# A three-layer feature-interaction kernel: first-layer chunks in rounded passes, transfers waited for slot by slot

## The chip, the cores and the metric

The kernel runs on one core of a Trainium2 chip. The number that counts is the device time of one launch in microseconds (us); the median of several runs stands for a kernel. Inside the core, TensorE (PE) multiplies matrices into PSUM banks, VectorE (DVE), ScalarE (ACT) and GpSimd (POOL) work elementwise, and SyncE (SP) here does nothing but issue DMA transfers.

## The reference, cut to what matters

```python
e = stack([tbl_f[ids[:, f]] for f in range(39)], axis=1)    # (1024, 39, 16)
x0 = xk = e
for W in (f0, f1, f2):            # (39*39, 128), (128*39, 128), (128*39, 128)
    z = einsum('bfd,bgd->bfgd', x0, xk).reshape(b, 39 * g, 16)
    xk = einsum('bpd,pm->bmd', z, W)
    outs.append(xk)
z = sum(concatenate(outs, axis=1), axis=-1)                  # (1024, 384)
h = relu(concatenate([z, dense_ctx], axis=1) @ W_top1 + b_top1)
h = relu(h @ W_top2 + b_top2)
y = h @ W_top3
```

Each layer multiplies the 39 embedding fields with what the layer before made, and mixes all the products by a weight matrix. The first layer's products are symmetric, so 780 different pairs of fields are left of 1521.

## The kernel before

**Tiles, groups, slots, units.** The 1024 examples are worked on in 8 tiles of 128 examples (2048 columns of example and embedding dimension). A tile has 4 groups of 512 columns, 32 groups in all (n = 4t + g). A group has 4 slots of 128 columns (j = 0 to 3, called A, B, C, D below), and each slot has 10 units (u = 0 to 9, four fields each, the last three). The loop over tiles is unrolled for tile 0 and tile 7, and is a device loop for tiles 1 to 6.

**The second layer** is most of the work. For a unit PE makes three matmuls over one PSUM bank of a ring of five: high weights by high x1 (L909), low weights by high x1 (L910), high weights by low x1 (L913). A value is split so: the high half is the value rounded to the reduced type fp32r, the low half is what is left, and three products of halves give the precision. A unit's bank is then scaled by the embeddings x0r and thereby emptied: by ACT for units 0, 1, 3, 4, 6, 7 and 9 (L613, four instructions), by DVE for units 2, 5 and 8 (L757, one instruction). A unit can only start when the scaling of the unit five before has freed its bank. DVE sums the scaled products in two reductions a slot (L774).

**The first layer** of group n+1 is made during group n, as seven chunks of PE work between the units of the second layer; the table FIRST_LAYER_AT says after which unit of which slot a chunk goes. Its data come in steps. POOL gathers the embeddings (L457), SP stores them to memory (`store_group`, L334 to L341) and reads them back shifted against each other (`shift_group`, L296 and L299; the 36 rows of the last chunk in `rest_group`, L309). POOL multiplies (L469), which makes the products of pairs, in the order 0, 1, 2, 3, 4, 6, 5. Chunks 0, 2 and 4 are split by POOL into a high half (`high_pair`, L480) and a low half (`low_pair`, L486), and PE takes them in three rounded passes (L888 to L890). Chunks 1, 3 and 5 go to PE unsplit, as one matmul of full precision (L876). Chunk 6 (WHOLE) has 36 rows only; SP copies its halves above each other (`stack_group`, L375 and L378), and PE takes them in one pass (L881). When the sum is done, ACT makes the high half of x1 (L604) and DVE the low half (L737) and a sum over it (L744).

**The gram matrices** of the third layer are made by PE in each slot from `spread` (POOL, L498) and the second layer's result. The third layer's own 39 matmuls run once a tile, in the first group of the next tile, so a group with them is longer than the three others.

**What sets the order.** Every engine runs its own instructions in the order of the program, and waits on semaphores. SP issues all of its transfers on one queue, one group after the other: store, shift, stack, rest, then the four slots of x0r (`x0r_slots`, L388). `x0r_ready` is one count for all four slots of a group: ACT, DVE and POOL wait for it at j = 0, and so for all four transfers. At the start ACT issues the load of the third layer's weights W2 (L637, 2.5 MB) right after the first x1 (L604) and goes on to scale.

Of the kernel before, what the change touches and what calls it, by code (L numbers as in the profile page):

```python
# [52 lines left out]
SPLIT = -(-CHUNKS // SPLIT_EVERY)  # L53

# [56 lines left out]
def cin_tower(nc, ids, bases, tables, ident, block_mask, w0a, w0b, w1, w2, dense_t, wt1, wt1d, bt1, wt2, bt2, wt3, out):  # L111
    with ExitStack() as ctx:
# [22 lines left out]
        W0h = sb("W0h", [128, SPLIT, CROSS], F32R)  # L135
        W0l = sb("W0l", [128, SPLIT, CROSS], F32R)
        pairs_h = sb("pairs_h", [128, SPLIT, GROUP_COLS], F32R)
        pairs_l = sb("pairs_l", [128, SPLIT, GROUP_COLS], F32R)
        W0 = sb("W0", [128, CHUNKS, CROSS])
        eye = sb("eye", [128, 128])  # L140
        W2 = sb("W2", [128, FIELDS, CROSS])
        gram = sb("gram", [128, FIELDS + 1, TILE_B])
        x2 = sb("x2", [128, X2_RING, CROSS])
# [9 lines left out]
        with nc.sbuf_tensor("moved", [128, 2 * PLACES + 2, GROUP_COLS], F32) as moved:  # L153
# [9 lines left out]
        dense3 = sb("dense3", [DENSE3, 2, BATCH // 2], F32R)  # L163
        WT1d3 = pairs_h[0:DENSE3, 3, :]
        dense3_raw = sb("dense3_raw", [DENSE3, 2, BATCH // 2])
        WT1d3_raw = W0[0:DENSE3, 0:HID1 // CROSS, :].rearrange("p k m -> p (k m)")
# [16 lines left out]
                  + [(WT1d3_raw, WT1d3, WT1d3[low_weights, :], low_weights)]  # L183
                  + [(dense3_raw[:, 0, :], dense3[:, 0, :], dense3[low_context, 0, :], low_context)]

                  + [(WT2_raw[:, c, :], WT2h[:, c, :], WT2l[:, c, :], every) for c in range(2)]
                  + [(dense3_raw[:, 1, :], dense3[:, 1, :], dense3[low_context, 1, :], low_context)])
# [33 lines left out]
        x0r_in = [sem("x0r_in0"), sem("x0r_in1")]  # L221
# [3 lines left out]
        pairs_low = sem("pairs_low")  # L225
        w0_high = sem("w0_high")
# [45 lines left out]
        def x0r_ready(t, g):  # L272
# [44 lines left out]
        def _(sp):  # L317
# [4 lines left out]
            sp.dma_start(eye[:], ident).then_inc(weights_in, 16)  # L322
# [39 lines left out]
            def rest_group(t, g):  # L362

                n = t * GROUPS + g
                if isinstance(n, int) and n == 1:
                    sp.wait_ge(pairs_used, CHUNKS)
                else:
                    sp.wait_ge(pairs_low, (n - 1) * SPLIT)
                rest_dma(sp, g)

            def stack_group(t, g):
# [3 lines left out]
                sp.dma_start(pairs_h[REST:2 * REST, SPLIT - 1, :].bitcast(F32), pairs_h[0:REST, SPLIT - 1, :].bitcast(F32)  # L375
                             ).then_inc(stacked_in, 16)
                sp.wait_ge(pairs_low, n * SPLIT)
                sp.dma_start(pairs_h[2 * REST:3 * REST, SPLIT - 1, :].bitcast(F32), pairs_l[0:REST, SPLIT - 1, :].bitcast(F32)  # L378
                             ).then_inc(stacked_in, 16)

            def x0r_slots(t, g, slots):
# [4 lines left out]
                for j in slots:  # L386
# [4 lines left out]
                                 ).then_inc(x0r_in[g % 2], 16)  # L391

            def side_rows(t, g, left):

                stack_group(t, g)
                if left:
                    rest_group(*((t, g + 1) if g + 1 < GROUPS else (t + 1, 0)))
                x0r_slots(t, g, (1, 2, 3))

            def body(t, first, left):  # L400
                for g in range(GROUPS):
# [5 lines left out]
                    if not first:  # L407
                        sp.wait_ge(*x0r_ready(t - 1, g))
# [15 lines left out]
            for dst, src in ((WT1_raw[:], wt1), (WT1d3_raw, wt1d), (dense3_raw[:], dense_t),  # L424
# [9 lines left out]
        def _(pool):  # L434
# [37 lines left out]
            def pair_place_free(t, g, o):  # L472
                n = t * GROUPS + g
                pool.wait_ge(*product_made(n, o))
                if not (isinstance(n, int) and n < 2):
                    pool.wait_ge(pairs_used, (n - 1) * CHUNKS + o + 1)

            def high_pair(g, o):
                height, q = chunk_rows(o), o // SPLIT_EVERY
                pool.tensor_copy(pairs_h[0:height, q, :], product_parts(g, o)[1][0:height, :]).then_inc(pairs_high, 1)  # L480

            def low_pair(t, g, o):
                n = t * GROUPS + g
                height, q = chunk_rows(o), o // SPLIT_EVERY
                pool.wait_ge(pairs_high, (n - 1) * SPLIT + q + 1)
                pool.tensor_tensor(pairs_l[0:height, q, :], product_parts(g, o)[1][0:height, :],  # L486
                                   pairs_h[0:height, q, :].bitcast(F32), ALU.subtract).then_inc(pairs_low, 1)

            def make_spread(t, i):
                slot = t * SLOTS + i  # L490
                g, j = divmod(i, SLOTS_G)
                if j == 0:

                    pool.wait_ge(*x0r_ready(t, g))
# [9 lines left out]
            def split_high(numbers):  # L504
                for n in numbers:
# [5 lines left out]
                    elif n == 3:  # L511
                        pool.wait_ge(tower_in, 6 * 16)
                    elif n == 8:
# [68 lines left out]
        def _(act):  # L582
# [6 lines left out]
            nc.scalar.activation(W0h[:], W0[:, 0:CHUNKS:SPLIT_EVERY, :], ACT.Copy).then_inc(w0_high, 1)  # L589
# [8 lines left out]
            def high_x1(t, g):  # L598
# [5 lines left out]
                nc.scalar.activation(x1h[:, g % 2, :], x1_ps[:], ACT.Copy).then_inc(x1_high, 1)  # L604

# [29 lines left out]
            high_x1(0, 0)  # L635
            act.wait_ge(w1_low, UNITS)
            act.dma_start(W2[:], w2).then_inc(w1_in, 16)  # L637

            def body(t, first, left):
                for i in range(SLOTS):  # L640
                    g, j = divmod(i, SLOTS_G)
                    if j == 0:
                        act.wait_ge(*x0r_ready(t, g))
# [3 lines left out]
                    for u in SCALAR_UNITS:  # L647
# [6 lines left out]
                        if first and (i, u) == COPY_X0R_AT:  # L654
                            copy_x0r(1)
                        if HIGH_X1_AT == (j, u) and (g + 1 < GROUPS or left):
# [44 lines left out]
        def _(dve):  # L701

            dve.wait_ge(weights_in, 64)
            nc.vector.tensor_tensor(W0[:], w0_a, w0_b, ALU.add).then_inc(w0_summed, 1)
# [8 lines left out]
            nc.vector.tensor_tensor(W0l[:], W0[:, 0:CHUNKS:SPLIT_EVERY, :], W0h[:].bitcast(F32), ALU.subtract  # L713
                                    ).then_inc(w0_low, 1)
            dve.wait_ge(w0_low, 1)
            nc.vector.tensor_copy(W0h[0:REST, SPLIT - 1, :], W0l[0:REST, SPLIT - 1, :].bitcast(F32)).then_inc(w0_low, 1)
# [383 lines left out]
```

## Time and profile before

| what | us |
|---|---|
| median of 3 runs | 1277.37 |
| lowest and highest of them | 1276.92, 1278.8 |
| the profiled execution's own time | 1282.84 |
| its span, first to last instruction | 1281.0 |

The rows further down come from the profiled execution. Their times count from the start of its span. A row of a timeline gives the start, the duration, the engine, the line and operation, what was written and read, how many instructions the row joins, and in brackets the idle time before it with what ended it. Durations of matmuls are modelled with their pipelining, so the distance between two starts says more than a duration does. "SPq" is SP's issuing of a transfer, not the transfer. A tile takes 147.2 us in the device loop.

### The profile page before, as it was taken

What the parts mean: (1) busy time and instruction counts of PE and PEld (TensorE: products, weight loads), DVE (VectorE), ACT (ScalarE), POOL (GpSimd) and SP (SyncE); (2) the same over time, 40 slices, a digit from 0 to 9 for tenths busy, and PEclk for the clock granted to TensorE, in tenths of its full rate; (3) what the DMA queues carried; (4) which work ended last, traced back from release to release, by engine and by line L of the source; (5) the groups of instructions that cost most, each with busy time, mean ns of one, the idle gap of its engine ahead of it and who ended that gap; (6) DMA issues with size and microseconds to landing.
All of it is one profiled execution on the core that took longest, in us unless ns stands there. A gap on an engine that the chain in (4) does not pass through costs nothing. (4 is left out here: it accounts for less than half of the span.)

```text
span 1281.0 us, 21317 instructions
## 1 busy us (share of the span) xinstructions
PE 1239.7 (97%) x5566; PEld 976.2 (76%) x5566; DVE 1012.8 (79%) x770; ACT 1012.2 (79%) x3637; POOL 918.5 (72%) x962
## 2 busy tenths in 40 slices
PE   6899999999999999999999999999999999999989
PEld 6567767877777777877778777877778777877767
DVE  2477877789867988788887898688887888779992
ACT  1477977788778989788887988788887888789961
POOL 7599877788787887688786888778876887842200
PEclk9799999999999999999999999999999999999999
DMA  6625555555555555545655565555565555553100
GB/s 188 184 52 81 80 80 80 78 56 42 77 75 79 79 80 80 75 17 71 80 80 79 80 77 61 44 63 80 80 80 79 63 41 70 72 79 7 42 17 1
DMA packets 778823, 90.55 MB, mean 71 GB/s; under 512 B 750504, under 2 KB 757160, under 8 KB 778496
## 3 DMA queue, kind: packets, MB, share of 16 engines
q1 hardware_dynamic: 768190, 84.42, 49.1%
q0 software_dynamic: 10240, 2.58, 1.8%
q10 hardware_dynamic: 322, 2.82, 0.5%
q14 instruction: 52, 0.43, 0.1%
q8 instruction: 19, 0.31, 0.1%
HBM read 76.47 MB, written 8.72 MB: 67 GB/s over the span
## 5 line engine op out<-in xcount | busy, mean ns | idle before, releaser
L613 ACT ACTIVATE scaled<-ring,x0r 128x128 f32<-128x128 f32 x3456 | 963.5, 443 | 198.3 <-PE ring L913 171.9
L774 DVE TENSOR_REDUCE x<-scaled 128x64 f32<-128x2560 f32 x256 | 719.3, 2810 | 0.1
L909 PE MATMUL ring<-W1h,x1h 128*128 128x512 f32 (+1 forms) x1280 | 573.8, 448 | 19.7 <-DVE scaled L757 10.8
L913 PE MATMUL ring<-W1h,x1l 128*128 128x512 f32 (+1 forms) x1280 | 496.7, 388 | 0.0
L910 PE MATMUL ring<-W1l,x1h 128*128 128x512 f32 (+1 forms) x1280 | 496.1, 388 | 0.0
L757 DVE TENSOR_TENSOR scaled<-ring,x0r 128x512 f32<-128x512 f32 x384 | 263.5, 686 | 212.7 <-PE ring L913 202.0
L457 POOL DMA_INDIRECT emb<-in_tables,idx x320 | 309.4, 967 | 80.3 <-issue 79.0
L469 POOL TENSOR_TENSOR moved<-moved 128x512 f32<-128x512 f32 (+1 forms) x217 | 280.2, 1292 | 64.3 <-DMA moved<-rows 63.2
L909 PEld LDWEIGHTS ring<-W1h,x1h 128*128 128x128 f32 x1280 | 242.2, 189 | 110.1 <-DVE scaled L757 28.7
L910 PEld LDWEIGHTS ring<-W1l,x1h 128*128 128x128 f32 x1280 | 242.7, 190 | 59.1 <-issue 20.9
L913 PEld LDWEIGHTS ring<-W1h,x1l 128*128 128x128 f32 x1280 | 241.2, 188 | 50.8 <-DVE x1l L737 0.4
L498 POOL TENSOR_TENSOR spread<-x0r,mask 128x320 f32<-128x320 f32 x128 | 95.2, 743 | 112.9 <-PE gram_ps L922 72.6
L486 POOL TENSOR_TENSOR pairs_l<-moved,pairs_h 128x512 fp32r<-128x512 f32 x124 | 159.4, 1285 | 8.9 <-POOL moved L469 5.7
L876 PE MATMUL x_ps<-moved,W 128*128 128x512 f32 (+1 forms) x200 | 103.9, 606 | 0.4 <-DVE moved L729 0.4
L935 PEld LDWEIGHTS misc_ps<-gram,W 128*128 128x128 f32 x624 | 91.1, 190 | 14.0 <-issue 3.4
L935 PE MATMUL misc_ps<-gram,W 128*128 128x128 f32 x624 | 92.2, 274 | 0.0
L922 PE MATMUL gram_ps<-spread,x 128*128 128x320 f32 x256 | 90.4, 434 | 1.6 <-DVE x L774 1.1
L480 POOL CAST pairs_h<-moved 128x512 fp32r<-128x512 f32 x124 | 75.3, 607 | 0.2
L625 ACT ACTIVATE gram<-gram_ps 128x320 f32<-128x320 f32 x128 | 65.3, 510 | 8.2 <-PE gram_ps L922 8.2
L922 PEld LDWEIGHTS gram_ps<-spread,x 128*128 128x128 f32 x256 | 47.3, 188 | 15.6 <-issue 3.7
L876 PEld LDWEIGHTS x_ps<-moved,W 128*128 128x128 f32 (+1 forms) x200 | 38.3, 192 | 12.8 <-issue 3.7
L888 PE MATMUL x_ps<-pairs_h,W0h 128*128 128x512 f32 x93 | 38.7, 416 | 3.8 <-POOL pairs_l L486 3.8
(78 smaller groups left out, 407.5 us busy)
## 6 DMA issues: line engine op xcount, KB each, us to landing
moved<-rows SPq DMA_DIRECT2D x96, 512.0 KB, 5.2
moved<-rows SPq DMA_DIRECT2D x93, 78.0 KB
rows<-emb SPq DMA_DIRECT2D x96, 72.0 KB
emb<-in_tables,idx POOLq DMA_INDIRECT x320
moved<-rows SPq DMA_DIRECT2D x64, 40.0 KB
W<-in_w SPq DMA_DIRECT2D x1, 2496.0 KB, 9.9
W<-in_w ACTq DMA_DIRECT2D x1, 2496.0 KB, 10.7
x0r<-rows SPq DMA_DIRECT2D x120, 19.5 KB, 11.9
```

The lines of the kernel that those rows point to most:

```text
L457: pool.indirect_dma_start(emb[0:lanes, g % 2, i, :], None, tables, bass.IndirectOffsetOnAxis(ap=idx[0:lanes, g, i:i + 1], axis=0)).then_in ...
L469: pool.tensor_tensor(other[0:height, :], one[0:height, :], other[0:height, :], ALU.mult).then_inc(products_made, 1)
L486: pool.tensor_tensor(pairs_l[0:height, q, :], product_parts(g, o)[1][0:height, :], pairs_h[0:height, q, :].bitcast(F32), ALU.subtract).the ...
L613: last = nc.scalar.activation(scaled[:, i % 2, pair, :, j2], ring[u % RING][:, (f - a) * CROSS:(f - a + 1) * CROSS], ACT.Copy, scale=x0r[: ...
L757: nc.vector.tensor_tensor(scaled[:, i % 2, q:q + 2, :, :].rearrange("p q m j -> p q j m"), ring[u % RING][:].rearrange("p (q j m) -> p q j ...
L774: nc.vector.tensor_reduce(x2[:, i % X2_RING, cols], scaled[:, i % 2, :, cols, :].rearrange("p q m j -> p m q j"), AX.XY, ALU.add).then_inc ...
L876: mm = nc.tensor.matmul(x1_ps[:], W0[used, o, :], product_parts(g, o)[1][used, :], start=first, stop=last)
L909: nc.tensor.matmul(dst, x1h[:, g % 2, c], W1h[:, w], start=True, stop=False)
L910: nc.tensor.matmul(dst, x1h[:, g % 2, c], W1l[:, w], start=False, stop=False)
L913: nc.tensor.matmul(dst, x1l[:, g % 2, c], W1h[:, w], start=False, stop=True).then_inc(unit_made, 1)
L922: nc.tensor.matmul(gram_ps[:, 0:(FIELDS + 1) * SLOT_B], x2[:, i % X2_RING, :], spread[:, i % SPREAD_RING, :, :].rearrange("p f b -> p (f b)"),
L935: mm = nc.tensor.matmul(misc_ps[:, 0:TILE_B], W2[:, f, :], gram[:, f, :], start=(f == 0), stop=(f == FIELDS - 1))
```

## The change

1. **Odd chunks rounded.** Chunks 1, 3 and 5 of groups 1 to 31 also go to PE in three rounded passes. POOL makes their products as before; ACT makes the high half (`high_odd`), DVE the low half (`low_odd`), at places in their streams given by two tables. W0h and W0l hold all chunks.
2. **A ring for the halves.** The halves share four places and one for chunk 6 (`pair_place`). POOL's high half of chunk 4 must now wait until PE has used chunk 0 of the same group (`place_used`); the other chunks wait for a chunk of the group before, and ACT's chunk 5 waits for chunk 1 of the same group.
3. **Places on PE.** Chunks 5 and 6 go behind units 2 and 4 of slot C, where they went behind units 1 and 3.
4. **x0r slot by slot.** Each slot of x0r has its own semaphore; ACT, DVE and POOL wait for one slot at a time.
5. **SP's order.** Behind stack come x0r's slots 1 to 3, then rest; rest waits for the stack to have landed. The low half of chunk 6 is written in place of its product, and SP stacks it from there.
6. **Memory.** W0 and the identity share memory with gram, the tower's context with x1h and x1l; a wait in the tower's split follows from that.

```diff
-FIRST_LAYER_AT = ({4: 0, 7: 1}, {1: 2, 4: 3, 7: 4}, {1: 5, 3: 6}, {})
+FIRST_LAYER_AT = ({4: 0, 7: 1}, {1: 2, 4: 3, 7: 4}, {2: 5, 4: 6}, {})
+HIGH_ODD_AT = {(3, 3): 1, (0, 1): 3, (1, 6): 5}
+LOW_ODD_AT = {(3, 4): 1, (0, 4): 3, (1, 4): 5}
...
+        def pair_place(g, o):
+            return PAIR_RING if o == WHOLE else (WHOLE * (g % 2) + o) % PAIR_RING
+        def place_used(n, o):
+            if o == WHOLE:
+                return pairs_used, n * CHUNKS
+            if o >= PAIR_RING:
+                return pairs_used, n * CHUNKS + o - PAIR_RING + 1
+            return pairs_used, (n - 1) * CHUNKS + o + WHOLE - PAIR_RING + 1
...
-            return x0r_in[g % 2], (t * (GROUPS // 2) + g // 2) * SLOTS_G * 16
+            return x0r_in[g % 2][j], (t * (GROUPS // 2) + g // 2) * 16
...
-                    pool.wait_ge(pairs_used, (n - 1) * CHUNKS + o + 1)
+                if not (isinstance(n, int) and n < 2 and (o < PAIR_RING or o == WHOLE)):
+                    pool.wait_ge(*place_used(n, o))
...
+            def high_odd(t, g, o):
+                n = t * GROUPS + g
+                act.wait_ge(*product_made(n, o))
+                if not (isinstance(n, int) and n < 2 and o < PAIR_RING):
+                    act.wait_ge(*place_used(n, o))
+                nc.scalar.activation(pairs_h[:, pair_place(g, o), :], product_parts(g, o)[1], ACT.Copy
+                                     ).then_inc(odd_high, 1)
...
             high_x1(0, 0)
+            high_odd(0, 1, 1)
             act.wait_ge(w1_low, UNITS)
             act.dma_start(W2[:], w2).then_inc(w1_in, 16)
...
+            def low_odd(t, g, o):
+                n = t * GROUPS + g
+                dve.wait_ge(odd_high, (n - 1) * ODD + o // 2 + 1)
+                q = pair_place(g, o)
+                nc.vector.tensor_tensor(pairs_l[:, q, :], product_parts(g, o)[1], pairs_h[:, q, :].bitcast(F32),
+                                        ALU.subtract).then_inc(odd_low, 1)
...
-                if o % SPLIT_EVERY or isinstance(n, int) and n == 0:
+                if isinstance(n, int) and n == 0:
                     mm = nc.tensor.matmul(x1_ps[:], W0[used, o, :], product_parts(g, o)[1][used, :],
                                           start=first, stop=last)
...
-                    pe.wait_ge(pairs_low, (n - 1) * SPLIT + q + 1)
+                    if o % 2:
+                        pe.wait_ge(odd_low, (n - 1) * ODD + o // 2 + 1)
+                    else:
+                        pe.wait_ge(pairs_low, (n - 1) * SPLIT + o // SPLIT_EVERY + 1)
+                    nc.tensor.matmul(x1_ps[:], W0h[used, o, :], pairs_h[used, q, :], start=first, stop=False)
+                    nc.tensor.matmul(x1_ps[:], W0l[used, o, :], pairs_h[used, q, :], start=False, stop=False)
+                    mm = nc.tensor.matmul(x1_ps[:], W0h[used, o, :], pairs_l[used, q, :], start=False, stop=last)
```

On DVE, where slot D ends and the next group's slot A begins, in the device loop, this is the order before (S is where the sum over x1 goes; the rows that only set registers carry some of the waits):

```order
L757 TENSOR_TENSOR scaled<-ring3,x0r 128x2x2x128 [waits unit_made]
L744 ISA
L744 TENSOR_REDUCE S<-x1_ps 128x32
L754 REGISTER_ALU [waits x0r_in1]
L755 ISA [waits x2_summed]
L757 TENSOR_TENSOR scaled<-ring2,x0r 128x2x2x128 [waits unit_made]
```

And after the change:

```order
L796 TENSOR_TENSOR scaled<-ring3,x0r 128x2x2x128 [waits unit_made]
L783 ISA
L783 TENSOR_REDUCE S<-x1_ps 128x32
L774 ISA
L776 TENSOR_TENSOR pairs_l<-moved,pairs_h 128x512 [waits odd_high]
L839 ISA
L793 REGISTER_ALU [waits x0r_in0_0]
L794 ISA [waits x2_summed]
L796 TENSOR_TENSOR scaled<-ring2,x0r 128x2x2x128 [waits unit_made]
```

The low half of chunk 1 (`low_odd`, L776) now stands between the sum over x1 and the first scaling of slot A; two more such rows stand at the ends of slots A and B.

On SP, in the body of the device loop, behind the shift, this is one group before (pairs_h is where the stack is made, moved takes rest's rows):

```order
L375 DMA pairs_h<-pairs_h 36x512 [waits pairs_high]
L378 DMA pairs_h<-pairs_l 36x512 [waits pairs_low]
L309 DMA moved<-rows 16x1x512 [waits pairs_low]
L309 DMA moved<-rows 16x1x512
L309 DMA moved<-rows 20x1x512 x2
L387 REGISTER_ALU
L388 DMA x0r<-rows 128x39x1 [waits gram_made]
```

And after, from slot 3 of x0r on; the stack's two transfers and the slots 1 and 2 stand right ahead:

```order
L406 DMA x0r<-rows 128x39x1 [waits gram_made]
L386 ISA
L327 DMA moved<-rows 16x1x512 [waits stacked_in]
L327 DMA moved<-rows 16x1x512
L327 DMA moved<-rows 20x1x512 x2
L405 ISA
L406 DMA x0r<-rows 128x39x1 [waits gram_made]
```

The transfers of rest (L309, now L327) have gone from behind the stack to between slot 3 of one x0r and slot 0, and their wait is for the stack to have landed.

On ACT, at the start of the program, before (W2 are the third layer's weights):

```order
L594 ACTIVATE x0r<-misc_ps 128x4x39 [waits ones_set,x0r_turned]
L604 ACTIVATE x1h<-x1_ps 128x512 [waits pairs_used]
L637 DMA W2<-in_w2 128x4992 [waits w1_low]
L613 ACTIVATE scaled<-ring0,x0r 128x128 [waits unit_made,x0r_copied]
L613 ACTIVATE scaled<-ring0,x0r 128x128 x3
```

And after (L613 is now the copy of x0r, L640 the scaling):

```order
L613 ACTIVATE x0r<-misc_ps 128x4x39 [waits ones_set,x0r_turned]
L623 ACTIVATE x1h<-x1_ps 128x512 [waits pairs_used]
L630 ACTIVATE pairs_h<-moved 128x512 [waits products_made]
L665 DMA W2<-in_w2 128x4992 [waits w1_low]
L640 ACTIVATE scaled<-ring0,x0r 128x128 [waits unit_made,x0r_copied]
```

The high half of chunk 1 of group 1 (`high_odd`, L630), which waits for POOL's product, has come ahead of the load of W2 and of all scaling.

## Rows read from the trace of the kernel before

**Rows 1.** The page's first part: busy time, share of span, instructions.

```profile
PE 1239.7 (97%) x5566; PEld 976.2 (76%) x5566; DVE 1012.8 (79%) x770; ACT 1012.2 (79%) x3637; POOL 918.5 (72%) x962
```

**Rows 2.** Timeline of PE, slots A and B of a normal group (us).

```profile
736.83 1.02 PE L876 MATMUL x_ps<-moved,W 128*128 128x512 f32 x2
...
737.92 0.40 PE L910 MATMUL ring<-W1l,x1h 128*128 128x512 f32 x1
...
739.75 0.39 PE L888 MATMUL x_ps<-pairs_h,W0h 128*128 128x512 f32 x1
...
740.43 0.39 PE L909 MATMUL ring<-W1h,x1h 128*128 128x512 f32 x1
```

**Rows 3.** Timelines of PE, three starts of unit 3 in slot A.

```profile
612.81 0.50 PE L909 MATMUL ring<-W1h,x1h 128*128 128x512 f32 x1 [0.30 <-DVE scaled L757]
...
725.26 0.50 PE L909 MATMUL ring<-W1h,x1h 128*128 128x512 f32 x1 [0.27 <-DVE scaled L757]
...
759.34 0.39 PE L913 MATMUL ring<-W1h,x1l 128*128 128x512 f32 x1
760.02 0.50 PE L909 MATMUL ring<-W1h,x1h 128*128 128x512 f32 x1 [0.29 <-DVE scaled L757]
```

**Rows 4.** Timeline of DVE, slot C to the next slot A.

```profile
744.78 0.69 DVE L757 TENSOR_TENSOR scaled<-ring,x0r 128x512 f32<-128x512 f32 x1 [2.18 <-PE ring L913]
...
759.28 0.68 DVE L757 TENSOR_TENSOR scaled<-ring,x0r 128x512 f32<-128x512 f32 x1
759.88 0.68 DVE L744 TENSOR_REDUCE S<-x_ps 128x512 f32 x1
760.47 0.68 DVE L757 TENSOR_TENSOR scaled<-ring,x0r 128x512 f32<-128x512 f32 x1
```

**Rows 5.** Timeline of ACT, the same stretch.

```profile
749.65 0.62 ACT L604 ACTIVATE x1h<-x_ps 128x512 fp32r<-128x512 f32 x1
750.13 7.14 ACT L613 ACTIVATE scaled<-ring,x0r 128x128 f32<-128x128 f32 x27
```

**Rows 6.** Timeline of POOL, one group's round.

```profile
715.09 0.74 POOL L498 TENSOR_TENSOR spread<-x0r,mask 128x320 f32<-128x320 f32 x1 [0.41 <-POOL moved L469]
...
723.52 1.31 POOL L469 TENSOR_TENSOR moved<-moved 128x512 f32<-128x512 f32 x1
...
732.14 1.30 POOL L469 TENSOR_TENSOR moved<-moved 128x512 f32<-128x512 f32 x1 [1.74 <-DMA moved<-rows]
...
746.79 0.91 POOL L457 DMA_INDIRECT emb<-in_tables,idx  x1 [0.31 <-issue]
750.18 0.74 POOL L498 TENSOR_TENSOR spread<-x0r,mask 128x320 f32<-128x320 f32 x1 [1.15 <-DMA x0r<-rows]
```

**Rows 7.** Timeline of SP's issues, one group's round.

```profile
723.56 1.54 SPq L296 DMA_DIRECT2D moved<-rows  x4
...
730.96 16.95 SPq L388 DMA_DIRECT2D x0r<-rows  x4
750.48 5.57 SPq L334 DMA_DIRECT2D rows<-emb  x3
...
759.27 1.54 SPq L296 DMA_DIRECT2D moved<-rows  x4
```

**Rows 8.** Waits in the first tile (100 to 215 us): total, times, longest.

```profile
ACT scaled L613 <- DMA x0r<-rows: 11.8, 3, 4.0
```

**Rows 9.** Window 40 to 54: PE, PEld, DVE, ACT, POOL busy; clock; DMA share; GB/s.

```profile
40.00:54.00 14.00, 13.22 (x48) 9.68 (x47) 4.38 (x7) 9.95 (x37) 1.95 (x3) 0.88 0.89 322
```

**Rows 10.** Timelines of ACT and POOL at the start.

```profile
43.36 2.19 ACT L613 ACTIVATE scaled<-ring,x0r 128x128 f32<-128x128 f32 x8 [1.44 <-PE ring L913]
...
54.70 1.27 POOL L469 TENSOR_TENSOR moved<-moved 128x512 f32<-128x512 f32 x1 [12.14 <-DMA moved<-rows]
56.04 0.61 POOL L480 CAST pairs_h<-moved 128x512 fp32r<-128x512 f32 x1
...
57.95 2.50 POOL L469 TENSOR_TENSOR moved<-moved 128x512 f32<-128x512 f32 x2
```

**Rows 11.** Timelines of POOL and DVE in the last tile.

```profile
1227.94 1.18 POOL L498 TENSOR_TENSOR spread<-x0r,mask 128x320 f32<-128x320 f32 x1
...
1227.71 0.81 DVE L782 TENSOR_TENSOR pairs_h<-W,pairs_h 16x512 fp32r<-16x512 f32 x1
```

More of the change, by code:

```diff
@@ L53 @@
 SPLIT = -(-CHUNKS // SPLIT_EVERY)
+ODD = WHOLE // 2
+PAIR_RING = 4
 LANES = 4
@@ L220, in cin_tower @@
         x0r_copied = sem("x0r_copied")
-        x0r_in = [sem("x0r_in0"), sem("x0r_in1")]
+        x0r_in = [[sem(f"x0r_in{p}_{j}") for j in range(SLOTS_G)] for p in range(2)]
         first_products = sem("first_products")
@@ L225, in cin_tower @@
         pairs_low = sem("pairs_low")
+        odd_high = sem("odd_high")
+        odd_low = sem("odd_low")
         w0_high = sem("w0_high")
@@ L407, in body @@
                     if not first:
-                        sp.wait_ge(*x0r_ready(t - 1, g))
+                        for j in range(SLOTS_G):
+                            sp.wait_ge(*x0r_ready(t - 1, g, j))
                     store_group(t, g)
@@ L483, in low_pair @@
                 n = t * GROUPS + g
[L484 to L487, printed above, removed]
+                height, q = chunk_rows(o), pair_place(g, o)
+                product = product_parts(g, o)[1][0:height, :]
+                low = product.bitcast(F32R) if o == WHOLE else pairs_l[0:height, q, :]
+                pool.wait_ge(pairs_high, (n - 1) * SPLIT + o // SPLIT_EVERY + 1)
+                pool.tensor_tensor(low, product, pairs_h[0:height, q, :].bitcast(F32), ALU.subtract).then_inc(pairs_low, 1)
             def make_spread(t, i):
@@ L588, in _ @@
             act.wait_ge(w0_summed, 1)
-            nc.scalar.activation(W0h[:], W0[:, 0:CHUNKS:SPLIT_EVERY, :], ACT.Copy).then_inc(w0_high, 1)
+            nc.scalar.activation(W0h[:], W0, ACT.Copy).then_inc(w0_high, 1)
             def copy_x0r(g):
@@ L655, in body @@
                             copy_x0r(1)
+                        if (j, u) in HIGH_ODD_AT:
+                            o = HIGH_ODD_AT[j, u]
+                            go = g + 1 + (j == 3)
+                            if (go < GROUPS or left):
+                                high_odd(t + go // GROUPS, go % GROUPS, o)
                         if HIGH_X1_AT == (j, u) and (g + 1 < GROUPS or left):
@@ L794, in _ @@
             sum_x1(0, 0)
+            low_odd(0, 1, 1)
             def body(t, first, left):
@@ L814, in body @@
                                 sum_x1(t + (g + 1) // GROUPS, (g + 1) % GROUPS)
+                        if (j, step) in LOW_ODD_AT:
+                            go = g + 1 + (j == 3)
+                            if go < GROUPS or left:
+                                low_odd(t + go // GROUPS, go % GROUPS, LOW_ODD_AT[j, step])
                         if not left and (i, step) in SPLIT_LOW_AT:
@@ L880, in first_layer @@
                     pe.wait_ge(stacked_in, n * 2 * 16)
[L881 removed]
+                    mm = nc.tensor.matmul(x1_ps[:], W0h[0:3 * REST, WHOLE, :], pairs_h[0:3 * REST, PAIR_RING, :],
                                           start=first, stop=last)
                 else:
[L884 removed]
+                    q = pair_place(g, o)
                     if isinstance(n, int) and n == 1 and o == 0:
                         pe.wait_ge(w0_low, 2)
[L887 to L890 removed]
+                    if o % 2:
[5 more added lines that the diff above has]
+                    mm = nc.tensor.matmul(x1_ps[:], W0h[used, o, :], pairs_l[used, q, :], start=False, stop=last)
                 mm.then_inc(pairs_used, 1)
@@ L993, in hidden1 @@
                     pe.wait_ge(hid1_copied, k + 1)
-                nc.tensor.matmul(ring[k][:], WT1d3[:, rows], dense3[:, h, :], start=True, stop=False)
+                nc.tensor.matmul(ring[k][:], WT1d3[:, rows], dense3[h], start=True, stop=False)
                 for c in range(3):
```

66 lines of the change are left out of this document (29 added, 37 removed).

## Prediction

> **What bounds the kernel now.** I read the page's first part, then PE's timeline over one tile, and at each idle gap of PE the timeline of the engine named as its releaser. PE is busy 97% of the span, the others 72 to 79% [rows 1], so the time is PE's work plus PE's gaps. A tile lasts from 612.81 to 760.02, 147.2 us, and its last group, which has no third layer in it, from 725.26 to 760.02, 34.76 us [rows 3]; three such groups leave 147.2 − 3 × 34.76 = 42.9 us for the group with the third layer. The reader is to see in [rows 3] that all three starts of this unit have the same wait, for DVE's scaling: from 759.34 to 760.02 are 0.68 us, where a pass usually lasts 0.23 us (three of them 0.68, [rows 2]), so each group loses 0.45 us there. Why DVE is late shows in [rows 4]: it waited for PE at 744.78, then had no gap until the scaling at 759.28, which PE needs, ended. So 15.2 us of DVE's work stand against PE's stretch from 744.78 to 760.02, 15.24 us, and the rest of the group (725.26 to 744.78, 19.52 us) is PE's alone.
>
> **Rounded instead of full precision.** Chunk 1 starts at 736.83, and the second pass behind it at 737.92; less the 0.23 us of one pass that is 0.86 us. A rounded chunk takes from 739.75 to 740.43, 0.68 us [rows 2]. An odd chunk saves 0.18 us, three save 0.53 us per group, all on the path, since PE is the bound. Groups 1 to 31 have it: 31 × 0.53 = 16.4 us.
>
> **Chunk 5 and 6 one unit later.** Chunk 5 goes from behind unit 1 to behind unit 2 of slot C, that is from PE's own stretch into that which waits for DVE. The first stretch becomes 19.52 − 0.86 − 2 × 0.18 = 18.3 us. The second was 15.24 − 0.45 = 14.8 us of work and grows by 0.68 to 15.5, just over DVE's 15.2: the wait for DVE should be gone, and its 0.45 us with it. Together 33.8 us instead of 34.76.
>
> **The halves on ACT and DVE.** ACT's high half costs what x1h costs, 749.65 to 750.13, 0.48 us [rows 5]; three a group. The first stands in slot D, in a stretch in which ACT has no gap (27 instructions end to end behind 750.13) [rows 5], so it pushes ACT's later scalings by about 0.5 us, of which the five PSUM banks hide a part: between 0 and 0.5 us comes back as a wait of PE for ACT in slot A, and I take 0.25, the middle, as no row shows this place with one more instruction. DVE's low half costs what the sum over x1 costs, 759.88 to 760.47, 0.59 us [rows 4]. The first stands behind the scaling that PE waits for, so it doesn't lengthen the 15.2 us; the other two stand at the ends of slots A and B, ahead of the gap of 2.18 us before 744.78 [rows 4], which covers 3 × 0.59 = 1.8 us only just. A normal group then takes 33.8 + 0.25 = 34.05 us, 0.7 less than before; the bounds are 0.48 (ACT's whole 0.5 us on the path) and 0.98 (nothing). For the group with the third layer I count PE's 0.53 alone, as its PE stretches are 8 us longer and no wait for DVE need stand in them. A tile in the loop: 3 × 0.7 + 0.53 = 2.63 us, bounds 2.0 and 3.5.
>
> **DVE beside POOL.** The low half reads two operands from SBUF. The nearest rows are in the last tile: there DVE's subtraction with two such operands, at 1227.71, took 0.81 us, and POOL's spread that started at 1227.94 beside it took 1.18 us where the others take 0.74 [rows 11, 6]. So each may cost the other up to 0.44 us: 3 × 0.44 = 1.3 us more for POOL per group, and up to 1.29 us for DVE where POOL's instruction came first (the length of its multiplications) [rows 6]. I take POOL's cost, which its waits of 1.74 and 1.15 us per round [rows 6] cover. The Trainium skill, in "SBUF — State Buffer", section "Who interferes with whom", says that a DVE instruction with two SBUF inputs contends with GpSimd instructions that read SBUF, and that the one issued first holds the shared ports while the other blocks for the whole of it. The pair of rows agrees (0.44 us longer). By that rule POOL could lose up to 0.6 us three times, and the forecast would stay unless POOL has no time left, which is the slower rival below.
>
> **POOL's new wait.** The high half of chunk 4 now waits until PE has used chunk 0 of the same group, behind unit 4 of slot A. POOL's round from its spread at 715.09 to its last gather at 746.79 takes 32.6 us with a wait of 1.74 in it, and chunk 5's product, the last, ends 9.7 us into it (723.52 + 1.31) [rows 6]. Queued behind POOL's wait are its split of chunks 4 and 6, product 5 and all gathers. ACT wants product 5 behind unit 6 of slot B, 1.2 slots later. A slot is 34.76 / 4 = 8.7 us, and A and B hold five of the seven chunks and are some 0.7 us longer, so that is an estimate of 11.4 us: 1.7 us to spare. I cost the wait at nothing, covered by this; if the cover is gone, PE stalls by what is missing.
>
> **SP's order.** Shift is issued at 723.56 and again at 759.27, 35.7 us apart; x0r's four issues alone take 16.95 us [rows 7]. With the new order, x0r's slots go ahead of rest and behind the stack, which waits for POOL, now some 13 us later against PE. I put the queue's own work at 35.5 us, the round of 35.7 less a little for waits, since it has no long pause in it: 142 us a tile against a tile of 144.6, 98%. I take it as just covered, and this is the weakest point; the price if not is the second rival. The wait for single slots of x0r removes a wait of ACT in the first tile, three times and 11.8 us in all [rows 8]; PE's five banks hide a part of it, so what PE lost lies between 0 and 11.8 us, and I put it at half, 6 us.
>
> **The start.** ACT's scaling begins at 43.36 before, and POOL makes the first product of group 1 at 54.70 only, behind a wait of 12.14 us for the shift [rows 10], while the DMA engines were 89% busy with W2 [rows 9]. After the change ACT first waits for product 1, the first of the pair at 57.95 [rows 10], that is to 59.2 us if nothing else changed, 16 us later. But W2 is now loaded behind it, so the shift should land earlier: W2's 2.5 MB at 322 GB/s [rows 9] are 7.8 us, hence product 1 at some 52 us and ACT 9 to 10 us late. PE runs dry after five banks and stands still meanwhile; part comes back, since before PE waited for chunks of group 1 anyway. I take +1.5 to +6 us, against the first tile's gains of 4 × 0.53 = 2.1 us for chunks and up to 6 for x0r: zero, with −4 and +5 as ends.
>
> **Sum.** Six tiles × 2.63 = 15.8; the last tile has three groups of chunks to make, one of them beside the third layer: 2 × 0.7 + 0.53 = 1.9; the first tile and the start 0. That is 17.7 us off the profiled execution's 1282.84 (span 1281.0), 1265.1; the median of the runs stands 5.47 us below the profiled execution, so 1259.7, say **1260**. The bounds: 2.0 and 3.5 a tile give 1264 and 1254; with the first tile's ends 1249 to 1269.
>
> **Rivals.**
> (a) *The queue is the bound.* SP's round of 35.5 us replaces PE's 34.05 in normal groups, and the third-layer group wins back only part; 145.5 to 147 us a tile instead of 144.6: 1277.4 − 6 × 1.7 to 0 = 1267 to 1277. For it: 35.7 us between the shifts, and x0r's landings for which POOL waits 1.15 us at 750.18 [rows 6, 7]. Against: the group of 42.9 us gives time back in each tile.
> (b) *Slower: POOL tied to PE.* The loop PE's chunk 0, POOL's split, product 5, ACT's and DVE's halves, PE's chunk 5 closes inside a group. If POOL's time grows by 1.3 us (three spreads or splits beside DVE's low halves, [rows 11]) and it waits once more for rest's rows, as it now waits 1.15 to 1.74 us a round for transfers [rows 6], its 2.5 to 3.0 us exceed the 1.7 to spare, and what exceeds comes on top in every round: 0.8 to 1.3 us, and up to 2.3 where the halves behind it on ACT and DVE are then late too. It decides from 1.7 us on, and the time is above before's from 0.8 us a group on: 23 normal groups × 0.8 to 2.3 is 18 to 53 us on 1260, 1278 to 1313.
> (c) *More.* The first tile wins the 6 us of x0r and loses nothing at the start, and ACT costs nothing: 1242 to 1250.
> (d) *DVE stays the bound* in normal groups, since each of its three low halves is on the path: only the third-layer groups win, 8 × 0.53 = 4 us: 1273. It is said for by the 15.2 against 15.5 us, against by the gap of 2.18 us.
>
> **How the numbers follow.** Two runs of this kernel differ by some 0.2%, 2.6 us, so "same" is 1275 to 1280. Forecast (1250 to 1269): 0.60. (a) 0.16, half of it beyond 1272 and a third of it "same". (b) 0.13. (c) 0.05. (d) 0.06. Faster: 0.60 + 0.11 + 0.05 + 0.05 = 0.81; same: 0.06; slower: 0.13. The range takes in (d), and nearly all of (a), and leaves (b) and most of (c) out: 1248 to 1276.
>
> **What would show it.** Right: in the normal groups of the loop slots A to D take 34.0 us, the bracket at unit 3 of slot A names no DVE any more; L934 to L936 take 0.68 us a chunk for all six; POOL shows a short wait for PE ahead of chunk 4's high half, and no wait of PE for odd_low or the stack. Wrong: PE waits ahead of chunk 5 or 6 (POOL late), shift issues spaced by more than 34.1 us with PE waiting for x0r (queue), waits of DVE's scaling at unit 3 that stay, or more than 6 us lost ahead of slot 4 of the first tile. The prediction fails as a whole if POOL's chain from chunk 0 to product 5 takes over 11.4 us.

## The result and the profile after

The changed kernel takes 1273.55 us (median of 6 runs, 1269.58 to 1275.57) against 1278.35 us before (6 runs): a ratio of 0.9951, with a 95% interval from 0.9937 to 0.9966. It is faster, by 0.5%, where 1.4% were forecast, and 1273.55 lies inside the range. 4.8 us were gained of 17.7.

The profiled execution after took 1269.58 us, the lowest of its runs, and the one before 1282.84 us, above all of its runs. So the two traces lie 13.3 us apart where the medians lie 4.8 apart. They tell where time went, stretch by stretch; how much, the medians tell.

The page's first part of the changed kernel, which answers to [rows 1]:

```profile
PE 1222.9 (96%) x5659; PEld 989.4 (78%) x5659; DVE 1093.6 (86%) x863; ACT 1045.5 (82%) x3730; POOL 931.1 (73%) x962
```

PE is busy for 16.8 us less, close to the 16.4 us of 31 × 0.53. DVE has 93 more instructions, the low halves; by their own row on the page they take 0.95 us each, where the prediction had 0.59.

PE's timeline of the changed kernel, first one chunk in three rounded passes, then one group from unit 3 of slot A to the next unit 3 (answering to [rows 2, 3]):

```profile
714.79 0.40 PE L955 MATMUL ring<-W1h,x1h 128*128 128x512 f32 x1
...
716.71 0.39 PE L934 MATMUL x_ps<-pairs_h,W0h 128*128 128x512 f32 x1
716.94 0.39 PE L935 MATMUL x_ps<-pairs_h,W0l 128*128 128x512 f32 x1
717.16 0.39 PE L936 MATMUL x_ps<-pairs_l,W0h 128*128 128x512 f32 x1
717.39 0.39 PE L955 MATMUL ring<-W1h,x1h 128*128 128x512 f32 x1
...
747.44 0.40 PE L959 MATMUL ring<-W1h,x1l 128*128 128x512 f32 x1
748.04 0.50 PE L955 MATMUL ring<-W1h,x1h 128*128 128x512 f32 x1 [0.20 <-ACT scaled L640]
...
748.86 0.40 PE L955 MATMUL ring<-W1h,x1h 128*128 128x512 f32 x1
```

A chunk takes 717.39 − 716.71 = 0.68 us. The group takes 748.86 − 714.79 = 34.07 us; the forecast had 34.05, and before it was 34.76. DVE's bracket at unit 3 is gone, and one unit earlier ScalarE's has come, 0.60 us from start to start instead of 0.23.

So the ordinary group is what it was said to be, and the loss lies elsewhere. This table has the lengths of slots, from PE's start of one slot's unit 3 to the next slot's, as read from its timelines:

| slot (of 128) | before | after | what it is |
|---|---|---|---|
| 72 | 9.64 | 9.28 | slot A of an ordinary group |
| 32, 48, 64, 80, 96 | 14.32, 9.62, 9.63, 9.62, 9.61 | 10.75, 10.92, 10.83, 11.55, 11.27 | slot A behind the loop's return |
| 28, 44, 60, 76, 92, 108 | 9.60 to 9.62 | 9.86 to 9.95 | slot A of a tile's last group |
| 0 | 7.53 | 17.85 | the first slot |
| 10 | 7.66 | 12.31 | slot C in the first tile |

Against 9.3 us, the five slots behind the loop's return lose 1.45, 1.62, 1.53, 2.25 and 1.97, 8.8 us together, and the six of the last groups some 3.5 us. 12.3 us in all: nearly what the forecast missed (13.5). This is the trace of the fastest of the runs; in three of the kernels below that keep the loop and SP's order (low half short, W2 first, old places) the five returns lose 10.7, 9.9 and 11.2 us.

**The loop's return.** ScalarE's timeline of the changed kernel where tile 3 begins:

```profile
487.86 2.20 ACT L640 ACTIVATE scaled<-ring,x0r 128x128 f32<-128x128 f32 x7
492.68 2.18 ACT L640 ACTIVATE scaled<-ring,x0r 128x128 f32<-128x128 f32 x8 [2.62 <-PE ring L959]
```

and of the kernel before at the same place:

```profile
497.52 2.21 ACT L613 ACTIVATE scaled<-ring,x0r 128x128 f32<-128x128 f32 x7
500.95 4.52 ACT L613 ACTIVATE scaled<-ring,x0r 128x128 f32<-128x128 f32 x17 [1.22 <-PE ring L913]
```

The 7 instructions end the tile, and behind them ScalarE branches back. The next one comes 4.8 us after the first of the 7 now, 3.4 us before. The bracket names PE's bank, but PE had ended that unit at 488.5. What was missing, by the reading argued here, is ScalarE's own code. The DMA view of the changed kernel, by queue (q1 carries SP's transfers, q14 blocks of code; packets, MB, share of 16 engines), from 487.8 to 490.4:

```profile
q1 hardware_dynamic: 1856, 0.03, 40.8%
q0 software_dynamic: 28, 0.01, 1.6%
```

and from 490.4 to 491.4:

```profile
q1 hardware_dynamic: 490, 0.04, 34.7%
q0 software_dynamic: 30, 0.01, 7.5%
q14 instruction: 1, 0.01, 2.1%
```

In the first stretch q1 carries 1856 packets in 0.03 MB (x0r's, turned element by element), and no code moves; the block of code moves in the second, and ScalarE goes on behind it. SP's issues of the changed kernel show what was on the way:

```profile
469.77 13.31 SPq L406 DMA_DIRECT2D x0r<-rows  x3
483.22 6.40 SPq L327 DMA_DIRECT2D moved<-rows  x4
489.75 0.37 SPq L406 DMA_DIRECT2D x0r<-rows  x1
```

x0r's last slots and rest stand there since the change. In the kernel before, from 498.8 to 499.4, the same return has the queues to itself, as the 528 packets of q1 from 498.0 to 498.8 have just ended:

```profile
q14 instruction: 1, 0.01, 5.8%
```

The profile doesn't say for which engine a block is, but the distances do. In the changed kernel the block starts 2.87 to 3.67 us behind the start of the last 7, and ScalarE goes on 1.77 to 1.80 us behind the block, at all five returns. In the kernel before, at returns 2 to 5, the block starts after 1.43 to 1.47 us and ScalarE goes on 1.92 to 2.26 us behind it. So it is the block that comes late, by 1.4 to 2.2 us.

**The low half beside POOL.** DVE's timeline of the changed kernel in a tile's last group:

```profile
455.12 0.68 DVE L783 TENSOR_REDUCE S<-x_ps 128x512 f32 x1
455.72 2.35 DVE L776 TENSOR_TENSOR pairs_l<-moved,pairs_h 128x512 fp32r<-128x512 f32 x1
457.99 0.68 DVE L796 TENSOR_TENSOR scaled<-ring,x0r 128x512 f32<-128x512 f32 x1
```

and POOL's beside it:

```profile
456.21 1.30 POOL L488 TENSOR_TENSOR moved<-moved 128x512 f32<-128x512 f32 x1
458.66 0.74 POOL L516 TENSOR_TENSOR spread<-x0r,mask 128x320 f32<-128x320 f32 x1 [1.15 <-PE x_ps L936]
```

The low half of chunk 1 lasts 2.35 us instead of 0.68, until 0.56 us behind the end of POOL's multiplication. This is the contention that the prediction weighed with the Trainium skill ("SBUF — State Buffer", "Who interferes with whom"): the one issued first holds the shared ports, the other blocks. In most places the trace agrees. Where POOL's multiplication, subtraction, cast or spread had started first and more than 0.15 us of it was left, DVE's low half ended some 0.55 us behind it (it lasted 1.74 us at 715.01, in slot A of the ordinary group). Where DVE's started first, POOL's got longer, as here, 1.81 us for 1.29:

```profile
1127.26 0.68 DVE L776 TENSOR_TENSOR pairs_l<-moved,pairs_h 128x512 fp32r<-128x512 f32 x1
```

```profile
1127.29 1.81 POOL L507 TENSOR_TENSOR moved<-moved,pairs_h 36x512 fp32r<-36x512 f32 x1
```

The six low halves in the last groups, 2.31 to 2.41 us, are the ones that cost time, and by recorded starts they don't fit: DVE's start is 0.45 to 0.54 us ahead of the multiplication's. In all six POOL was in a gather at that moment, with the multiplication right behind it:

```profile
455.28 0.92 POOL L476 DMA_INDIRECT emb<-in_tables,idx  x1 [0.31 <-issue]
```

A gather alone doesn't hold DVE up (the low half at 465.24 lasted 0.67 us beside one). Why DVE had to wait in these six stays open.

### The profile page after: what moved, and what is told of

Read it like the earlier page. It is cut to its first block and busy times, and to the rows that moved or that the text cites. A ratio compares the mean times of both kernels' runs of the same rounds, so it can differ in the third digit from the quotient of the medians.

```text
span 1267.8 us, 21957 instructions
## 1 busy us (share of the span) xinstructions
PE 1222.9 (96%) x5659; PEld 989.4 (78%) x5659; DVE 1093.6 (86%) x863; ACT 1045.5 (82%) x3730; POOL 931.1 (73%) x962
## 5 line engine op out<-in xcount | busy, mean ns | idle before, releaser
L640 ACT ACTIVATE scaled<-ring,x0r 128x128 f32<-128x128 f32 x3456 | 967.5, 489 | 137.3 <-PE ring L959 107.9
L955 PE MATMUL ring<-W1h,x1h 128*128 128x512 f32 (+1 forms) x1280 | 544.8, 426 | 25.9 <-ACT scaled L640 18.9
L476 POOL DMA_INDIRECT emb<-in_tables,idx x320 | 315.3, 985 | 80.2 <-issue 76.8
L507 POOL TENSOR_TENSOR pairs_l<-moved,pairs_h 128x512 fp32r<-128x512 f32 x93 | 120.1, 1292 | 4.5 <-POOL moved L488 3.8
L776 DVE TENSOR_TENSOR pairs_l<-moved,pairs_h 128x512 fp32r<-128x512 f32 x93 | 88.4, 951 | 9.2 <-ACT pairs_h L630 9.2
L630 ACT ACTIVATE pairs_h<-moved 128x512 fp32r<-128x512 f32 x93 | 71.1, 764 | 15.5 <-POOL moved L488 15.5
L652 ACT ACTIVATE gram<-gram_ps 128x320 f32<-128x320 f32 x128 | 69.2, 540 | 8.1 <-PE gram_ps L968 8.1
L934 PE MATMUL x_ps<-pairs_h,W0h 128*128 128x512 f32 x186 | 74.6, 401 | 0.1
L936 PE MATMUL x_ps<-pairs_l,W0h 128*128 128x512 f32 x186 | 72.7, 391 | 0.0
```

Of the source, the lines that this page charges most:

```text
L476: pool.indirect_dma_start(emb[0:lanes, g % 2, i, :], None, tables, bass.IndirectOffsetOnAxis(ap=idx[0:lanes, g, i:i + 1], axis=0)).then_in ...
L507: pool.tensor_tensor(low, product, pairs_h[0:height, q, :].bitcast(F32), ALU.subtract).then_inc(pairs_low, 1)
L640: last = nc.scalar.activation(scaled[:, i % 2, pair, :, j2], ring[u % RING][:, (f - a) * CROSS:(f - a + 1) * CROSS], ACT.Copy, scale=x0r[: ...
L955: nc.tensor.matmul(dst, x1h[:, g % 2, c], W1h[:, w], start=True, stop=False)
```

## The experiments

All times are medians, beside runs of the kernel before on the same chip (1278.4, 1279.0 and 1278.1 us in the three groups of runs).

**SP's order undone.**

```diff
-                x0r_slots(t, g, (1, 2, 3))
                 if left:
                     rest_group(*((t, g + 1) if g + 1 < GROUPS else (t + 1, 0)))
+                x0r_slots(t, g, (1, 2, 3))
```

> SP's order behind the stack is undone: rest, then x0r's slots 1 to 3. In the changed kernel ScalarE's first scaling comes 4.7 to 5.5 us after the branch at the end of each loop round (before: 2.8 to 3.2), and the code it waits for is moved at 490.9 us, just when x0r's small packets of 4 bytes end. Theory A (the code's transfer stands behind x0r's packets): x0r now ends some 2.5 us later, so ScalarE resumes 6.5 to 8 us after the branch, PE loses 2 us more in each of 5 rounds, and the time rises from 1273.5 to about 1280. Theory B (ScalarE's longer code itself is what takes longer to come): 4.8 us stay, and the time stays within 2 us of 1273.5.

1347.1 us, a ratio of 1.054 (1.050 to 1.058): far off both expectations. ScalarE resumed 4.5 to 5.4 us after the branch, so this run says nothing for theory A. What cost the time stands in its waits over one tile (526 to 682 us), SP's own last:

```profile
POOL moved L488 <- DMA moved<-rows: 17.3, 4, 6.2
...
PE x_ps L924 <- DMA pairs_h<-moved: 8.0, 2, 4.5
```

```profile
SPq L327 <- DMA pairs_h<-moved: 18.1, 4, 5.2
```

SP stands still four times a tile, up to 5.2 us, since rest waits until the stack has landed and nothing is issued in between; in the changed kernel x0r's slots 1 to 3 stand there, and SP has no such wait (490 to 637 us). SP's shifts are therefore 39 to 40 us apart. PE waits for chunk 6's stack twice in this tile, up to 4.5 us, and its passes behind the first such wait are 0.43 us apart instead of 0.23. The queue bounds the kernel here, as in the prediction's rival (a), but by a wait that rival (a) did not have. The run doesn't bring the old order back, in which rest waited for POOL's low half. It shows that rest's new wait needs x0r's slots in front of it.

**x0r's transfers made easy.**

```diff
-                                 rows[g, 0:FIELDS, j * ROWS:(j + 1) * ROWS].rearrange("f r -> r f"),
-                                 allow_slow_non_contiguous=True
+                                 bass.AP(tensor=rows.tensor, offset=rows[g, j:j + 1, :].offset,
+                                         ap=[[FIELDS, 128], [1, FIELDS]])
```

> x0r's four transfers of a group read 128 rows of 39 neighbouring elements instead of the transposed ones (same bytes, 128 packets of 156 bytes instead of 4992 of 4; x0r's values are then other ones). Theory A: nothing stands before the code any more, ScalarE resumes 2 to 3 us after the branch, the first slot of each loop tile takes 9.3 us instead of 10.8 to 11.6, and the time falls by 5 x 1.5 to 2.3 us, to 1262 to 1266. Theory B: 4.8 us stay, and the time stays at 1271 to 1274, as no engine waits for x0r inside the loop.

1256.8 us. ScalarE's code is the same, and its timeline at the return of tile 3 reads:

```profile
482.68 2.20 ACT L640 ACTIVATE scaled<-ring,x0r 128x128 f32<-128x128 f32 x7
485.37 2.18 ACT L640 ACTIVATE scaled<-ring,x0r 128x128 f32<-128x128 f32 x8 [0.50 <-PE ring L959]
```

2.7 us instead of 4.8 (2.65 to 2.94 at the five returns), ScalarE goes on 1.75 to 1.79 us behind the block as before, and the slots behind the return take 9.29 to 9.32 us. Theory A holds, and B falls: it is x0r's transfers, and what they hold up in the queue, not ScalarE's longer code. More than forecast was won, because PE's wait in slot 10 went too (7.56 us): that stack stood behind the same queue.

**The low half of chunk 1 made short.**

```diff
-                nc.vector.tensor_tensor(pairs_l[:, q, :], product_parts(g, o)[1], pairs_h[:, q, :].bitcast(F32),
-                                        ALU.subtract).then_inc(odd_low, 1)
+                cols = slice(0, 16) if o == 1 and not (isinstance(n, int) and n == 1) else slice(0, GROUP_COLS)
+                nc.vector.tensor_tensor(pairs_l[:, q, cols], product_parts(g, o)[1][:, cols],
+                                        pairs_h[:, q, cols].bitcast(F32), ALU.subtract).then_inc(odd_low, 1)
```

> VectorE's low half of chunk 1 is made for 16 of the 512 columns only (groups 2 to 31; the other columns keep what stood there). Theory C (this instruction, which takes 0.68 to 2.4 us beside GpSimd's work, stands on the path): it takes some 0.1 to 0.3 us, the first slot of each tile's last group takes 9.3 us instead of 9.87, 0.6 us in each of 7 tiles, and the time falls by 4 to 6 us to about 1268. Rival: PE's wait there is for ScalarE's own added work, and then the slot stays at 9.8 us and the time at 1272 to 1274. ScalarE's resuming 4.8 us after the branch stays in both.

1265.8 us, and slot A of the last groups takes 9.28 to 9.32 us: theory C holds for those slots, 3.5 us by the traces; 2.8 more come from slot 10 (9.52 instead of 12.31), which was not expected. The rest of the 7.7 us between the medians no slot shows; the two profiled executions lie only 3.6 us apart, as the returns lost more in this one. The short instruction takes 0.16 us where POOL is idle. DVE's and POOL's timelines of this run at a last group show what it takes beside POOL:

```profile
453.84 1.71 DVE L777 TENSOR_TENSOR pairs_l<-moved,pairs_h 128x16 fp32r<-128x16 f32 x1
```

```profile
454.20 1.30 POOL L488 TENSOR_TENSOR moved<-moved 128x512 f32<-128x512 f32 x1
```

Even 16 columns last until POOL is done (POOL was in a gather at 453.84 here too). A length of 1.71 us costs PE nothing (nor does 1.74 us in slot 72 of the changed kernel) and 2.35 us costs it 0.6, so DVE has room for some 1.7 us at this place.

**The loop written out**, in the changed kernel and in the kernel before (the same edit):

```diff
-            with eng.Fori(1, TILES - 1) as t:
+            for t in range(1, TILES - 1):
                 body(t, False, 1)
```

> The changed kernel with the loop over tiles 1 to 6 written out, so that no engine branches back. Theories A and B: the first slot of tiles 2 to 7 takes 9.3 us instead of 10.8 to 11.6 (tile 2 too), 9 to 10 us are won, and the time is 1263 to 1266, if code read straight on comes in time. If reading code straight on is what stalls, the slots get longer at irregular places and the time is 1273 or more.

1260.0 us (1257.2 to 1261.3), a ratio of 0.986 (0.983 to 0.989).

> The kernel before with the loop over tiles 1 to 6 written out. Theory A (the loop's return costs PE time only where x0r's packets stand before ScalarE's code): before, PE loses nothing at returns 2 to 5 and 4.7 us at the first, so the time falls by 0 to 5 us, to 1273 to 1278, and the change without the loop is worth 1260 minus that, 13 to 18 us, as the forecast's sum said (17.7). Rival: writing the loop out saves as much in both kernels (13 us), the time is 1264 to 1266, and the change itself is worth 4 to 6 us.

1277.3 us, 0.998 (0.996 to 1.000). Without the loop's return the change is worth 17.2 us by these medians, which come from two groups of runs; by each one's ratio to the kernel before it is 15.6, and by the two profiled executions 16.4. The forecast's sum had 17.7. PE's starts of unit 3 in two tiles' first slots of the unrolled changed kernel:

```profile
489.58 0.39 PE L955 MATMUL ring<-W1h,x1h 128*128 128x512 f32 x1
...
634.66 0.40 PE L955 MATMUL ring<-W1h,x1h 128*128 128x512 f32 x1
```

145.1 us a tile, where 144.6 were forecast and the changed kernel with its loop takes 146.7. The last groups' slots A are at 9.3 us too: with the code written out, the low halves there last 1.4 to 1.5 us (slots 28 and 44), inside DVE's room. So the loop written out takes away both losses but for 1.5 us: in the first slots of tiles 2 to 5 the low half lasts 1.90 to 2.16 us now, and those slots take 9.51 to 9.79.

**x0r slot by slot alone**, in the kernel before: a semaphore for each slot, and ACT, DVE, POOL and SP waiting by slot as in the change.

> The kernel before with one part of the change alone: a semaphore for each slot of x0r, and ACT, DVE, POOL waiting slot by slot. If that wait is what held the first tile, slots 8, 12 and 16 take 9.6 us instead of 12.2, 11.9 and 11.7, and the time falls by some 6 us to 1272. Rival: the slots of x0r then come late one by one, since SP's queue still takes some 36 us a group, and 0 to 3 us are won: 1275 to 1278.

1276.4 us, 0.998 (0.996 to 0.999): the rival's end. Slots 8, 12 and 16 fell to 9.6 us, but slots 6, 10 and 14 rose from 7.97, 7.66 and 7.66 to 9.55, 8.23 and 9.62. The waits of the first tile (100 to 215 us) now have this, and no x0r any more:

```profile
PE x_ps L878 <- DMA pairs_h<-pairs_l: 3.9, 3, 1.8
```

The queue's lateness moved from x0r to the stack.

**W2's load first again.**

```diff
-            high_odd(0, 1, 1)
             act.wait_ge(w1_low, UNITS)
             act.dma_start(W2[:], w2).then_inc(w1_in, 16)
+            high_odd(0, 1, 1)
```

> The changed kernel, with the load of W2 back ahead of ScalarE's first high half. As the forecast's part on the start has it, the shift lands 8 us later behind W2, product 1 is ready at some 59 instead of 51 us, and ScalarE starts 8 us later: +3 to +8 us, 1276 to 1281, as the part that PE can't win back. Rival: PE has to wait for group 1's chunks anyway, and the time stays within 2 us of 1273.5.

1276.5 us, 2.9 us more, at the edge of what was expected: product 1 came at 55.4 instead of 51.2 us, 4.2 us later and not 8.

**Chunks 5 and 6 at their old places.**

```diff
-FIRST_LAYER_AT = ({4: 0, 7: 1}, {1: 2, 4: 3, 7: 4}, {2: 5, 4: 6}, {})
+FIRST_LAYER_AT = ({4: 0, 7: 1}, {1: 2, 4: 3, 7: 4}, {1: 5, 3: 6}, {})
```

> The changed kernel with chunks 5 and 6 back behind units 1 and 3 of slot C. As the forecast has it, PE waits for DVE at unit 3 of slot A again (0.45 us in each normal group), less what ScalarE's added work costs there already (0.25): a normal group of 34.3 to 34.5 us instead of 34.08, 5 to 10 us in all, 1279 to 1284. Rival: the waits at that place are ScalarE's and DVE's together and don't depend on it: 34.1 us and 1272 to 1275.

1280.9 us, 7.3 more than with the change, and slower than before: the size is as expected (an ordinary group has 9.41 + 9.77 + 7.59 + 7.84 = 34.6 us), the mechanism not. PE's timeline at chunk 5 and at the next unit 2 of slot A:

```profile
739.24 0.50 PE L934 MATMUL x_ps<-pairs_h,W0h 128*128 128x512 f32 x1 [0.17 <-DVE pairs_l L776]
...
755.35 0.50 PE L955 MATMUL ring<-W1h,x1h 128*128 128x512 f32 x1 [0.16 <-ACT scaled L640]
```

Not the scaling of unit 8 is what PE waits for at the old place, but chunk 5's own low half, which DVE makes at the end of slot B.

**The start, and the one stack.** In the unrolled kernel the first high half went behind unit 6 of slot 0, with W2's load behind it; then, beside that, group 3's stack went ahead of the shift.

```diff
-            high_odd(0, 1, 1)
-            act.wait_ge(w1_low, UNITS)
-            act.dma_start(W2[:], w2).then_inc(w1_in, 16)
...
+                        if first and (i, u) == (0, 6):
+                            high_odd(0, 1, 1)
+                            act.wait_ge(w1_low, UNITS)
+                            act.dma_start(W2[:], w2).then_inc(w1_in, 16)
+                        if first and (i, u) == (0, 9):
+                            high_odd(0, 1, 3)
```

> The unrolled kernel (1260.0), and the first high half of chunk 1 for group 1 not ahead of ScalarE's scaling but behind unit 6 of slot 0, with W2's load behind it, and VectorE's low half there too. If ScalarE's wait of 9.95 us at the start costs PE what slot 0 shows (17.85 us against 7.5 before), slot 0 falls to 9 to 12 us; a part returns in slots 1 and 2, where PE waits for group 1's chunks: 2 to 6 us are won, 1254 to 1258. Rival: the start is bound by the shift's landing and POOL's products anyway, so slot 3 ends where it did, and the time stays at 1259 to 1261.

1253.0 us (1252.0 to 1253.9), 0.980 (0.977 to 0.982): 7 us less than the unrolled kernel. PE's wait at the start in the changed kernel, and then in this one:

```profile
52.96 0.79 PE L955 MATMUL ring<-W1h,x1h 128*128 128x512 f32 x1 [7.58 <-ACT scaled L640]
```

```profile
53.23 0.50 PE L959 MATMUL ring<-W1h,x1h 128*128 128x512 f32 x1 [2.23 <-ACT scaled L640]
```

Slot 0 fell from 19.35 to 9.21 us, slot 1 rose from 10.76 to 14.62, and slot 3 ends 5.8 us earlier.

```diff
                     store_group(t, g)
+                    if (t, g) == (1, 0):
+                        stack_group(0, GROUPS - 1)
                     shift_group(t, g)
```

> As the run before, and for group 3 alone SP issues the stack of chunk 6 ahead of the shift instead of behind it. In the changed kernel PE waits 2.9 us for this stack in slot 10, once, and a stretch at the lower clock follows. If the stack's place behind the shift is the reason, slot 10 takes 7.6 us instead of 11.75 and 4 us more are won: 1250 to 1254. Rival: the halves themselves come late, and slot 10 stays above 10 us.

1252.1 us (1250.4 to 1256.2). Slot 10 takes 7.57 us instead of 11.27, so the stack's place was the reason; slot 14 rose by 1.2 us, and the medians, 0.9 us apart, don't tell this kernel from the one before it. These two are the fastest versions, 2.0% below the kernel before.

## Why the prediction was wrong

The forecast was 1260, the measured time 1273.55: the sign held, the size was a quarter of what was said. By its steps:

- **Rounded instead of full precision:** held. 0.68 us a chunk, and PE 16.8 us less busy.
- **Chunks 5 and 6 one unit later:** the outcome held, 34.07 us a group against 34.05. PE's wait for DVE at unit 3 went. The reason was only half told: the run with the old places shows that the same cost would have come there through chunk 5's low half.
- **ScalarE's added work:** held. 0.25 us were taken; PE's wait at unit 2 is 0.20, or 0.37 from start to start.
- **DVE beside POOL:** this step failed in its choice. It named up to 1.29 us for DVE and then charged POOL instead. The wait is DVE's, up to 1.7 us at chunk 1's low half, and the sentence that this instruction "doesn't lengthen the 15.2 us" was true of the old chain and missed the next one: DVE's scalings in slot A come late behind it. 0.6 us in six groups, 3.5 us. POOL's instructions do get longer in other places (1.81 us for 1.29), and PE doesn't wait for that.
- **SP's order:** this is the step that failed. It asked what x0r and rest do to each other and to PE, found them "just covered", and inside the loop no wait of PE for the queue is seen. What it left out is that ScalarE's code comes by the same DMA engines: the new order put x0r's packets right where the loop returns. 8.8 us or more, and none of the rivals had it.
- **x0r by slot:** put at 6 us of the first tile; alone it gave 2.6, since the queue's lateness went to the stack.
- **The start:** put at zero together with the first tile's gains. By the trace slot 15 ends 0.85 us earlier than before, so the sum held, but by luck, out of two larger terms: moving the first high half gave 7 us, and slot 10 lost 4.6 us to a stack that the prediction did not see coming. In the window of [rows 9] the changed kernel reads

```profile
40.00:54.00 14.00, 5.64 (x20) 3.50 (x19) 2.97 (x4) 3.30 (x10) 8.88 (x10) 0.77 0.71 195
```

PE is busy for 5.64 us instead of 13.22, and the granted clock over it is 0.77 instead of 0.88. Two sums of this step are off: 52 − 43.36 is 8.6 us for ScalarE's delay, not 9 to 10, and its own terms give ends of −3.9 and +6.6, not −4 and +5.

- **POOL's new wait:** held. POOL reaches it early (its spread and the work behind it wait 80.0 us for PE's chunk 0 over the whole kernel, 24 times), and PE never waits for chunk 5. Rival (b) did not come about.
- **The sum:** without the loop's return it measures 15.6 to 17.2 us. In those two traces tiles 2 to 6 gain 2.46 us each, where 2.63 were forecast. The missing 13.5 are, by the trace, 8.8 for the return and 3.5 for the low half, with 1.2 left over, about what the runs scatter. The trace's own gain of 13.3 can't be set against that: in the profiled execution before, the first return alone cost 4.7 us (slot 32), in the run with x0r slot by slot, which has before's loop, 1.8.
- **The rivals' numbers:** (a) gave 1267 to 1277 and (d) 1273, and the time fits both, but neither mechanism: an ordinary group takes 34.07 us, not 35.5 as in (a), nor 34.76 as in (d). Only the last group of a tile, 34.6, comes near (d), for the low half in its slot A.

## What to carry to other kernels

When transfers are put in another order, look at what else is moved by the DMA engines at that time: a loop's return needs code, and a transfer of many small packets in front of it stops an engine that waits for no data at all; writing a loop out takes the question away. An instruction that shares a resource with another engine's is priced by the other one's longest instruction, also the one that comes next there, and followed into the next stretch, also where the present chain has already ended ahead of it. Where a forecast sets several terms of a stretch against each other to zero, each is worth a run of its own: here the zero held 7 us.

## What was not expected of the hardware

A subtraction of 16 columns lasted 1.71 us beside POOL's multiplication, as long as it had to wait and not as long as it works. Where POOL's instruction had started first, DVE's low half ended some 0.55 us behind POOL's end. The low half of 2.35 us had started 0.5 us ahead of the POOL instruction that held it up, while POOL was still in a gather; what gave POOL the ports there stays open. The gap at the loop's return is put down to PE's bank in the profile; only the DMA queues show the block of code, at 490.90 us, behind x0r's packets, and ScalarE goes on 1.75 to 2.26 us behind such a block, in three kernels.
